# Attention and mixture-of-experts layer on eight cores: residual loads on another queue, a buffer exchange, two more chunks loaded early, and six re-timed steps

**Trace summary.** One profiled execution on the slowest core, in us unless ns is written; L12 is line 12 of the kernel. 1 busy time (PEld: TensorE's weight loads), 2 busy tenths in 40 slices (PEclk: granted clock), 3 DMA queues, 4 the chain that ended last, 5 costly groups with the idle time before them and its releaser, 6 DMA issues.

```text
span 1805.2 us, 26870 instructions; the slowest of 8 cores (1777.6 to 1805.2 us)
## 1 busy us (share of the span) xinstructions
PE 1521.1 (84%) x11613; PEld 920.0 (51%) x11668; DVE 681.2 (38%) x946; ACT 576.3 (32%) x776; POOL 289.9 (16%) x382
## 2 busy tenths in 40 slices
PE   4997997959999999957998885896889777896595
PEld 1443444636666454423475754674565756565242
DVE  1553664748787655501121211221121212110098
ACT  1221337959999311100012121231212212122112
POOL 3020001000000000312111222332343123221000
PEclk9998998979999999878999997998999888998798
DMA  9989997999999956998469999969996999949955
GB/s 159 173 140 125 113 110 114 129 141 115 116 120 118 207 149 175 218 130 181 105 122 221 195 224 204 182 137 214 262 168 141 182 222 216 180 99 217 296 207 220
DMA packets 66533, 304.55 MB, mean 169 GB/s; under 512 B 26976, under 2 KB 27360, under 8 KB 40800
## 3 DMA queue, kind: packets, MB, share of 16 engines
q0 software_dynamic: 49584, 202.65, 72.4%
q1 hardware_dynamic: 15680, 96.00, 15.7%
q10 hardware_dynamic: 1152, 4.19, 0.6%
HBM read 557.36 MB, written 93.45 MB: 361 GB/s over the span
## 4 chain that ended last, share of the span: by engine, by line
PE 54%; DMA 34%; DVE 6%; POOL 2%; issue 2%; ACT 1%; SPq 0%; ACTq 0%; DVEq 0%; POOLq 0%
DMA go<-wgu,spidx 8%; PE pd L1068 7%; PE Sps L898 6%; PE AOps L927 6%; PE pc L937 6%; PE pQ L854 5%; DMA wd<-wdn_b,spidx 4%; DMA Ygt<-y1d,idxall 4%; DMA pk<-Dsb,idxall 4%; PE pG L1042 4%; PE pU L1050 3%; PE pG L987 3%; PE pV L833 3%; PE pK L813 3%; DMA QTA<-r_all 3%; PE pU L995 2%
## 5 line engine op out<-in xcount | busy, mean ns | idle before, releaser
L1174 ACT ACTIVATE F<-Sps 128x1024 bf16<-128x1024 f32 x288 | 280.4, 1025 | 34.6 <-PE Sps L905 34.6
L1199 ACT ACTIVATE gs<-pG 128x512 bf16<-128x512 f32 x143 | 85.5, 598 | 525.6 <-PE pG L1042 353.4
L1068 PE MATMUL pd<-wd,hT 128*128 128x0 bf16 x1408 | 207.9, 295 | 39.6 <-ACT Dsb L1211 21.1
L1042 PE MATMUL pG<-ygT,gu 128*128 128x0 bf16 x1376 | 186.6, 295 | 16.0 <-issue 8.3
L898 PE MATMUL Sps<-QTA,KTA 70*128 70x512 bf16 (+3 forms) x768 | 175.0, 329 | 20.5 <-DMA QTA<-r_all 18.7
L1642 DVE TENSOR_TENSOR hT<-gs,pU 128x512 bf16<-128x512 bf16 x88 | 60.6, 688 | 326.9 <-PE pU L1050 326.9
L1211 ACT ACTIVATE Dsb<-pd 128x512 bf16<-128x512 f32 x176 | 96.5, 600 | 253.9 <-PE pd L1068 212.2
L927 PE MATMUL AOps<-F,VA 128*128 128x512 bf16 (+3 forms) x768 | 172.9, 327 | 0.2 <-ACT F L1174 0.2
L1050 PE MATMUL pU<-ygT,gu 128*128 128x0 bf16 x1376 | 170.7, 279 | 0.0
L1068 PEld LDWEIGHTS pd<-wd,hT 128*128 128x128 bf16 x1408 | 98.4, 100 | 134.1 <-ACT Dsb L1211 20.6
L1042 PEld LDWEIGHTS pG<-ygT,gu 128*128 128x128 bf16 x1376 | 140.0, 105 | 33.8 <-DMA gu<-wgu 8.3
(11 more groups left out here) (208 smaller groups left out, 1651.2 us busy)
## 6 DMA issues: line engine op xcount, KB each, us to landing
gu<-wgu POOLq DMA_DIRECT2D x97, 1024.0 KB, 17.8
wdn_b<-wdn POOLq DMA_DIRECT2D x32, 1408.0 KB, 45.4
wd<-wdn_b SPq DMA_DIRECT2D x32, 1408.0 KB, 15.8
wqT<-wqt POOLq DMA_DIRECT2D x8, 1024.0 KB, 62.8
woT<-wot POOLq DMA_DIRECT2D x16, 512.0 KB, 20.2
ACC<-xo SPq DMA_DIRECT2D x8, 1024.0 KB, 20.6
y1f<-ACC SPq DMA_DIRECT2D x8, 1024.0 KB, 5.8
fin<-y1f SPq DMA_DIRECT2D x8, 1024.0 KB
```

What stands on the lines that cost most here:

```text
L1042: i = e.matmul(pG[v % 2][:].shape_from_register(shape), w[:, 128 * a:128 * (a + 1)], yT[:, CAP * a:CAP * (a + 1)].shape_from_register(shap ...
L1068: i = e.matmul(pd[m % 3][:].shape_from_register(shapes[1 + a]), h[fc][:, 128 * a:128 * (a + 1)], wd[d % RWD][:, 512 * fc:512 * (fc + 1)] . ...
L1174: e.activation(F[G % 4][:], Sps[G % 2][:], AF.Exp).then_inc(s_ae, 1)
```

**Starting point.**

- time: 1822.99 us (1821.54 to 1823.39)
- profiled execution: 1807.08 us, span of its slowest core 1805.2 us
- spans of the eight cores: 1777.6 to 1805.2 us
- busy: PE, VectorE, ScalarE, GpSimd: 84%, 38%, 32%, 16%
- granted clock of the eight cores: 0.928 to 0.937
- GpSimd's queue (q0) and SyncE's (q1), share of 16 DMA engines: 72.4%, 15.7%
- chain that ended last: PE 54%, DMA 34%, DVE 6%

**Reference program.**

```python
xq = rms_norm(x @ wq.T); xk = rms_norm(x @ wk.T); xv = x @ wv.T     # 32 query, 8 KV heads of 64
scores = q @ k.T / sqrt(64) + alibi, window of 1024                # softmax, then @ v
x = layernorm(x + out @ wo.T)                                      # D = 2048
probs = softmax(x @ gate_w.T); w, ids = top_k(probs, 2)            # 8 experts, d_ffn 1408
routed = sum over e of gates_e * ((silu(x @ w_gate_e) * (x @ w_up_e)) @ w_down_e)
shared = (silu(x @ sw_gate) * (x @ sw_up)) @ sw_down
y = layernorm(x + routed + shared)
```

**Modification.**

- The residual tiles 0 and 1 are loaded on ScalarE's queue after exps 90 and 144 of 288; before, SyncE loaded them between the query rows of heads 8, 9 and 10.
- The buffers hst and Ygt4 change places, so that the first shared product waits for the second normed tile's store and no longer for all eight bf16 stores.
- Four chunks of the first expert, not two, have buffers of their own and are loaded in the shared stage. They are issued behind the gathers of the first expert, not ahead of them. The ring's later loads each start two chunks earlier.
- Two casts of down weights (wdn_b) and the first two chunks of the first spill move from the shared stage to its end and to the first expert's last chunk.
- The spills' down quarters stand after chunks 1, 2, 3, 6 in place of 3, 4, 5, 7, with the load of the last at chunk 2 in place of 4; hTs is loaded after chunk 6 of the last expert, not 8.

```diff
--- before.py
+++ after.py
@@ -38,11 +38,12 @@
 ORDER = [0, 1, 2, 8, 3, 4, 9, 5, 6, 10, 7]
 NPRE0, NPRE1, NPRE = 10, 30, 4 * NE
 ACC_AT = (124928, 133120, 43008, 51200, 59392, 100352, 108544, 116736)
-GU_ONCE = (18, 19)
+GU_ONCE = (18, 19, 20, 21)
+XO_AT = (90, 144)
 GU_TILE = (0, 2, 3, 4, 5, 6, 7)
 RGU, RGO, RWD, RYG = 7, 2, 3, 5
-SWD_AT = (4, 6, 8, 10)
-SPILL_DOWN_AT = {3: 0, 4: 1, 5: 2, 7: 3}
+SWD_AT = (4, 7, 9, 10)
+SPILL_DOWN_AT = {1: 0, 2: 1, 3: 2, 6: 3}
 
 
 
@@ -199,19 +200,19 @@
     hT = [sb(f"hT{i}", 26624 + 1024 * i, [128, CAP], BF16)
           for i in range(NF)]
     hTo = [sb(f"hTo{i}", 37888 + 1024 * i if i < 5 else
-              141312 + 1024 * (i - 5) if i < 9 else
+              137216 + 1024 * (i - 5) if i < 9 else
               210944 if i == 9 else 6272, [128, CAP], BF16)
            for i in range(NF)]
     gu = [sb(f"gu{i}", ACC_AT[GU_TILE[i]], [128, 32 * 128], BF16)
           for i in range(RGU)]
-    gux = [sb(f"gux{i}", 190464 + 8192 * i, [128, 32 * 128], BF16)
-           for i in range(2)]
+    gux = [sb(f"gux{i}", 190464 + 8192 * i if i < 2 else
+              RD + 8192 * (i - 2), [128, 32 * 128], BF16) for i in range(4)]
     wd = [sb(f"wd{i}", (67584, 78848, RE)[i], [128, NF * 512], BF16)
           for i in range(RWD)]
-    Ygt = [sb(f"Ygt{i}", (90112, 94208, 206848, 133120, 137216)[i],
+    Ygt = [sb(f"Ygt{i}", (90112, 94208, 206848, 133120, 141312)[i],
               [128, D], BF16) for i in range(RYG)]
     gs = [sb(f"gs{i}", 98304 + 1024 * i, [128, 512], BF16) for i in range(2)]
-    hst = [sb(f"hst{i}", 141312 + 2048 * i, [128, TC], BF16)
+    hst = [sb(f"hst{i}", 137216 + 2048 * i, [128, TC], BF16)
            for i in range(2)]
     go = [sb(f"go{i}", RD + 8192 * i, [128, 32 * 128], BF16)
           for i in range(RGO)]
@@ -219,8 +220,8 @@
            for i in range(4)]
 
 
-    hTs = sb("hTs", 43008, [128, NF * TC], BF16)
-    swd = [sb(f"swd{i}", (RD, 116736, 133120, 100352)[i],
+    hTs = sb("hTs", 100352, [128, NF * TC], BF16)
+    swd = [sb(f"swd{i}", (RD, 122880, 43008, 54272)[i],
               [128, NF * 512], BF16) for i in range(4)]
     fin = [sb(f"fin{i}", (RA, RA + 8192, 162816, 171008)[i], [128, D], F32)
            for i in range(4)]
@@ -341,7 +342,7 @@
     s_rd = sem("route_dve")
 
     s_y1f = [sem(f"y1_f32_stored{i}") for i in range(NT)]
-    s_gu = s_wo[1:]
+    s_gu = s_wo[1:] + [sem("gate_up_once_ld")]
     s_go = s_wv[:RGO]
     s_wdo = s_wq[:RWD]
     s_wd = [sem(f"down_ld{i}") for i in range(RWD)]
@@ -446,8 +447,9 @@
     GU_SLOT, GU_TURN, GU_PREV = [], [], []
     for k in range(NF * (NE + 1)):
         extra = k in GU_ONCE
-        GU_SLOT.append(RGU if extra else k % RGU if k < GU_ONCE[0]
-                       else (k - 2) % RGU)
+        GU_SLOT.append(RGU + GU_ONCE.index(k) // 2 if extra else
+                       k % RGU if k < GU_ONCE[0] else
+                       (k - len(GU_ONCE)) % RGU)
         same = [i for i in range(k) if GU_SLOT[i] == GU_SLOT[k]]
         GU_TURN.append(16 * (2 if extra else len(same) + 1))
         GU_PREV.append(None if extra or not same else same[-1])
@@ -528,7 +530,9 @@
                     ).then_inc(s_gu[GU_SLOT[k]], 16)
 
     def load_go(e, o):
-        if o >= RGO:
+        if o < RGO:
+            e.wait_ge(s_eu, v_done(*chunk_at(GU_ONCE[2 + o])))
+        else:
             w, fc = (o - RGO) // NF, (o - RGO) % NF
             e.wait_ge(s_eu, v_done(ORDER.index(NE + w) + 1, fc))
         b = o % RGO
@@ -637,7 +641,6 @@
             bound[n] = e.to_reg(last)
         for k in range(RGU):
             load_gu(e, k)
-        pool_casts(e, NPRE1, NPRE)
 
         e.wait_ge(s_tki, 16)
         e.wait_ge(s_rtl, 32)
@@ -649,19 +652,17 @@
             ).then_inc(s_tks, 16)
         for k in range(RGU, NF):
             load_gu(e, k)
-        for k in GU_ONCE:
-            load_gu(e, k)
         e.wait_ge(s_tkl, 16)
         for g in range(RYG):
             gather(e, g // 4 + 1, g % 4)
-        e.wait_ge(s_rd, R_SPI)
-        for o in range(RGO):
-            load_go(e, o)
         for c in range(NF - RGU, NF):
             if 5 <= c < 9:
                 g = c - 5 + RYG
                 gather(e, g // 4 + 1, g % 4)
             load_gu(e, c + RGU)
+            if 6 <= c < 10:
+                load_gu(e, GU_ONCE[c - 6])
+        pool_casts(e, NPRE1, NPRE)
 
         def gather_next(turned):
             if turned and turned[1] % 2:
@@ -676,7 +677,7 @@
                     o = NF * (ORDER[spill - 1] - NE) + c + RGO
                     if o < 3 * NF:
                         load_go(e, o)
-                if late and c == 4:
+                if late and c == 2:
                     load_down(e, late, 3)
                 if chunk(main, c) in GU_NEXT:
                     load_gu(e, GU_NEXT[chunk(main, c)])
@@ -687,6 +688,10 @@
                         e.dma_start(swd[n][:], WDN[r:r + 128, :]
                                     ).then_inc(s_swd[n], 16)
                 gather_next(turned_at_unit(i, c))
+                if i == 0 and c == NF - 1:
+                    e.wait_ge(s_rd, R_SPI)
+                    for o in range(RGO):
+                        load_go(e, o)
                 if late and c == 7:
                     for a in range(4):
                         scatter(e, late, a)
@@ -723,10 +728,6 @@
             elif 4 <= s < NH:
                 e.dma_start(QTA[s % 4][69:70, :], r_lo[32 + s:33 + s, :]
                             ).then_inc(s_qxl[s % 4], 16)
-            if s in (8, 9):
-                t = s - 8
-                e.dma_start(ACC[t][:], XO[128 * t:128 * (t + 1), :]
-                            ).then_inc(s_xl[0], 16)
         e.wait_ge(s_qsc, 4 * NT)
         e.dma_start(rtab[:], RTAB).then_inc(s_rtl, 16)
         e.dma_start(tokv[:], TOKV).then_inc(s_rtl, 16)
@@ -763,7 +764,7 @@
         for t in range(2):
             e.dma_start(fin[t][:], Y1F[128 * t:128 * (t + 1), :]
                         ).then_inc(s_yl[t], 16)
-        e.wait_ge(s_eu, v_done(NP - 1, 8))
+        e.wait_ge(s_eu, v_done(NP - 1, 6))
         e.wait_ge(s_hst[0], 16 * 6)
         e.wait_ge(s_hst[1], 16 * 5)
         e.dma_start(hTs[:].rearrange("p (f c) -> p f c", c=TC),
@@ -1086,7 +1087,8 @@
             e.wait_ge(s_gev, 8 * main)
             for fc in range(NF):
                 k = chunk(main, fc)
-                e.wait_ge(s_gu[GU_SLOT[k]], GU0 + GU_TURN[k])
+                e.wait_ge(s_gu[GU_SLOT[k]], GU_TURN[k] +
+                          (GU0 if GU_SLOT[k] <= RGU else 0))
                 gate_up(main, fc, chunk_tile(k), shapes[0])
                 if spill:
                     if fc == 0:
@@ -1173,6 +1175,10 @@
                 e.wait_ge(s_qmm, 4 * NT)
             e.activation(F[G % 4][:], Sps[G % 2][:], AF.Exp
                          ).then_inc(s_ae, 1)
+            if G in XO_AT:
+                t = XO_AT.index(G)
+                e.dma_start(ACC[t][:], XO[128 * t:128 * (t + 1), :]
+                            ).then_inc(s_xl[0], 16)
         for t in range(NT + 2):
             if t < NT:
                 e.wait_ge(s_lst, 8 * t + 6)
@@ -1289,7 +1295,7 @@
         done(e.memset(Ygt[0][:], 0.0))
         done(e.memset(Ygt[1][:], 0.0))
         done(e.memset(Ygt[2][:], 0.0))
-        e.wait_ge(s_y1d, 16 * NT)
+        e.wait_ge(s_y1f[1], 16)
         shared_hidden(0)
         e.wait_ge(s_rp, 1)
         done(e.tensor_copy(r["tot"][:], pL[:, 128:192]))
@@ -1420,6 +1426,7 @@
         done(e.tensor_copy(cnt[:], r["cf"][:, 0:5 * NI]), R_CNT)
         e.wait_ge(s_y1f[1], 16)
         done(e.memset(Ygt[3][:], 0.0))
+        e.wait_ge(s_y1d, 16 * NT)
         done(e.memset(Ygt[4][:], 0.0), R_YGT)
 
     def dve_program(e):
```

**Forecast.** PE was taken to bound the kernel nearly everywhere, with the DMA queues also full behind the shared stage. The terms 17 + 28 - 12 + 15 + 9 = 57 us took 1823 to 1766 us, range 1742 to 1790 us.

**Outcome.** The kernel now needs 1.6% less time.

The changed kernel takes 1792.14 us (median of 4 runs, 1791.66 to 1797.72) against 1822.38 us for the kernel before beside it: a ratio of 0.9841 (0.982 to 0.9861), 30.2 us faster. Repeated later with new runs of both, it gave 0.9837 (0.9817 to 0.9857), so the prediction's 1766 us, a gain of 57 us, was about twice too much.

A forecast was written before the change was run, and what follows sets the result against it.

The forecast's parts named there:

- Attention: Attention: of PE's one wait, 18.7 us for a query row behind two residual tiles on SyncE's queue, 17 us go.
- Shared stage: Shared stage: PE's waits of 20.0 us for hst and 10.7 us for the first gather nearly go, 28 us.
- Given back in the first experts: First expert: casts and the spill's first chunks now run where the queue is already full, giving back about 12 us.
- Spills: Three spill groups: waits for spilled down weights (26.5 us) and Dsb (21.1 us) shrink, about 5 us each, 15 in all.
- End: End of the kernel: hTs issued two chunks and a down quarter earlier saves about 9 of PE's 14.3 us wait.

The follow-up runs named there:

- the two kernels beside which the kernel before takes 1807.7 us: Changed kernel with two chunks of the first expert in place of four, ratio 0.9929; changed kernel with spills' scatters and hTs ahead in their queues, ratio 0.9852.

**Why the prediction was right or wrong.**

**The main cause.** The kernel became 30 us faster (1822.4 to 1792.1 us) through two things. The two residual tiles no longer stand ahead of the query rows in SyncE's queue: put into the old kernel alone this gave 14.9 us, and taken out of the new one it cost 0.7%, 13 us. And the shared stage, in which the shared expert is computed beside the routing, became 32 us shorter, since its waits behind the slot table and the first gather went (29.2 to 2.4 us, mean of the eight cores); about 16 us of that were lost again in the first two experts. The earlier places of the spills and of the load of hTs, put back, changed the time by 3 us, which the runs cannot tell from nothing.

**Attention: right, but a loss behind it was put at nothing.** The forecast was 17 us from the one wait for a query row. The wait went, 18.3 us as a mean of the eight cores, and attention became 20.8 us shorter. Missed was the out projection behind it, which grew by 8.1 us, so that about 13 us were left. In it PE now waits 3.2 us for the last weights (not at all before) and 8.7 us for the normed tiles in place of 5.9 us, and its own work takes 2.3 us more. The step counted a stall removed as time won, without asking what loads had been catching up during it; that these loads are the reason is a reading, borne out by the DMA share of the out projection, which rose from 0.64 to 0.80 on the slowest cores. The Trainium skill (DMA: Bandwidth & Descriptors, section Queues, rings and completion order) says that each DMA engine takes descriptors in ring order and takes turns between the queues. The traces agree: a query row waited 18.7 to 20.2 us (slowest cores) behind the tiles in one queue and not at all with them in another. But the tiles were also issued 49 and 94 us later and 54 us apart in place of 9, and no run separates the two.

**Shared stage: right.** 28 us were forecast from the slot table and the first gather. The waits gave 26.8 us, and 5.3 us more came from PE's own work at a higher granted clock (0.97 to 1.00 in place of 0.91 to 0.92), together 32.1 us. With the two casts alone moved away the stage lost its wait for hst and 20 us. The rest went in the whole change, which also puts the gathers ahead of the first expert's extra loads and exchanges two buffers; these two were not tried apart.

**Given back in the first experts: right in kind and near in size.** 12 us were forecast, 16 us measured (1.1 in the first expert, 14.9 in the second). But of the two reasons named, only the casts count. With them moved into the out projection the second expert took 74.4 us and not 95.8 us, while the spill's chunks stayed where the change had put them; the out projection then grew by 18.4 us. The casts alone, moved in the old kernel, gave nothing: ratio 1.0017 (0.9999 to 1.0035), the shared stage 20 us shorter and the first two experts 26 us longer. What keeps a gain is the two chunks more of the first expert, loaded where the DMA engines had room at the end of the shared stage: with two chunks in buffers of their own in place of four the first expert took 88.0 us and not 77.4 us, and the ratio rose from 0.984 to 0.993, 16 us (two kernels that did not run beside each other).

**Spills: wrong, 15 us forecast, nothing measured.** The step took the wait for spilled down weights (26.5 us on the slowest core) and that for Dsb, the buffer of the down products that a scatter must empty first (21.1 us), as two costs that both shrink when the spills' down quarters move ahead. The first went and the second grew by as much: as means of the eight cores from 19.6 to 0.2 us and from 17.9 to 36.8 us, the sum from 37.5 to 37.0 us. In the first of the three groups the spill's scatters were issued from 1236.8 us on before the change and the first took 26.1 us to land; in the kernel after, issued from 1207.9 us on, it took 35.9 us. With the old places put back the time was 1795.2 us against 1792.1 us, ratios 0.9851 and 0.9841, the same within their intervals. Issuing the scatters ahead of a weight load took 13 us off the wait for Dsb and put 11 us on that for spilled gate and up weights.

**End: wrong, 9 us forecast, nothing measured.** The step read the load of hTs, the shared products for the last projection, as issued two chunks earlier. In SyncE's program it stands behind the last expert's last down load, which waits until that expert's first down quarter is done. The issues show it (all down loads and the load of hTs, with the start of the first and of the last), in the kernel before:

```profile
L557 SPq DMA_DIRECT2D wd<-wdn_b x32: 319/320/952, 728.8 to 1667.7; - x32
```

```profile
L769 SPq DMA_DIRECT2D hTs<-htd x1: 417/417/417, 1669.1 to 1669.1; - x1
```

And in the kernel after:

```profile
L770 SPq DMA_DIRECT2D hTs<-htd x1: 466/466/466, 1654.8 to 1654.8; - x1
```

```profile
L561 SPq DMA_DIRECT2D wd<-wdn_b x32: 319/320/949, 721.4 to 1653.3; - x32
```

The last down load is issued at 1653.3 us and hTs at 1654.8 us, 1.5 us later; in the kernel before the same two stand at 1667.7 and 1669.1 us, 1.4 us apart. The chunk that it waits for was never what held it. And with hTs really issued earlier (at 1612.9 us, ahead of that down load), its wait of 14 us went and the down load now behind it made PE wait 17.7 us.

**What the misses share.** Each step took a wait of PE as a cost of its own, and where the transfers that PE waits for follow one another, the next one showed. Two kernels with three reorderings in the expert groups (quarters; scatters and hTs) renamed waits and left the sum of these stages within 2 us. Of 57 us forecast, 24 (15 + 9) stood in those stages, and 8 more were lost in the out projection. The DMA engines are full through the first two experts (share 0.99 to 1.02 in the windows of the kernel after, core 2) and where PE waits in the later groups (1.03 in the wait for Dsb, 0.98 in that for hTs), but not throughout: in the stretches ahead of those waits the share is 0.42 to 0.80. The same page of the Trainium skill (section Rules for kernel authors) holds that spreading DMAs over SP, ACT and GpSimd does not help bandwidth, as they interleave on the same engines. The traces agree: in attention the engines have a share of 1.00 to 1.01 and move 122 to 127 GB/s with the residual tiles on either queue, and what changed is which transfers the tiles held up. Nor did a queue of its own shield a larger transfer: with the casts in the out projection two stores of 512 KB on ScalarE's queue took 23.4 and 29.3 us to land.

**Left open.** The out projection's loss of 8 us was 2 us in the two kernels beside which the kernel before takes 1807.7 us; what differs there was not found. Whether the later stages are held by the amount of DMA work or by an order that was not tried is open: the reorderings changed nothing, but the engines have room ahead of the waits, and no run took DMA work away from these stages or issued more of it there. Whether the residual tiles' new queue or their later issue freed the query row, and what the exchange of the two buffers is worth, no run shows.

**What to carry to other kernels.**

Before a wait is counted as a gain, ask which transfer PE will wait for next, and when. In attention the DMA engines were full all along and the wait was still worth 13 to 15 of its 18 us, and what was put off showed only in the out projection; in the expert groups PE waited for the next transfer at once, and the waits were worth nothing. Moving transfers paid where it filled a hole (the two chunks more) or took large transfers from ahead of small ones that were needed sooner (residual tiles and query rows, slot table and casts); moving the same work to another full place, like the casts, moved the wait with it. When a condition of a load is relaxed, read first what stands ahead of it in its issuing engine's program: the line ahead may be what holds it. And a wait read on the slowest core is one of eight: compare the mean of the cores.

**What the runs showed of the hardware that was not expected.**

- DMA engines that are busy for the whole window move quite different amounts: 137 to 147 GB/s in the first expert's first 35 us with the two casts in the queue, at a share of 1.02 to 1.06, and 167 to 175 GB/s in the same 35 us of the program with the casts elsewhere, at 1.01 to 1.02 (eight cores each). The share alone does not tell what is moved.
- Longer waits came with a lower clock and slower work: where PE's idle time in the shared stage fell from 29.2 to 2.4 us, the granted clock rose from 0.91 to 0.92 up to 0.97 to 1.00, and PE's own work there took 149.8 us in place of 155.1 us. Where waits grew, in the second expert, the clock fell (0.94 to 1.00 before, 0.90 to 0.96 after), and the own work took 76.1 us in place of 72.2 us.
- The same kernel took 1807.7 us (median) beside two of the kernels and 1822 to 1824 us beside all others, 0.9%, more than most effects measured here. Only kernels that ran beside each other, or their ratios to the same kernel, can be compared, and one trace should not be set against times from other runs.
